# Source order in two mirrored halves, with running scans in place of one-hot sums, in a two-layer graph network

**Profiler page.** The page is one execution under the profiler, slowest core; times in us unless marked ns, Lnnn a source line. Parts: engine busy times, 40 slices in busy tenths (PEclk is TensorE's granted clock), DMA queues, the critical chain, the costliest instruction groups (busy, mean ns, idle before and its releaser), DMA issues.

```text
span 4505.0 us, 45696 instructions
## 1 busy us (share of the span) xinstructions
PE 1796.4 (40%) x9368; PEld 1312.6 (29%) x9368; DVE 2094.2 (46%) x5231; ACT 1041.5 (23%) x2227; POOL 2583.5 (57%) x2495
## 2 busy tenths in 40 slices
PE   1000011110049204620014554458787587865632
PEld 0000011110049103520002222247543485434532
DVE  6675366666633002347536666584211832117332
ACT  0132122221025001123213333302343033430110
POOL 0277777777777667767777777400475004750377
PEclk9999999997579555555555555595687956879555
DMA  0132122221120000013213333221100211002233
GB/s 13 41 108 85 40 70 71 72 73 27 53 65 0 2 0 10 22 51 108 87 46 98 102 95 101 75 60 27 34 6 4 59 30 32 6 5 58 52 94 79
DMA packets 336857, 232.12 MB, mean 52 GB/s; under 512 B 230914, under 2 KB 258930, under 8 KB 336818
## 3 DMA queue, kind: packets, MB, share of 16 engines
q1 hardware_dynamic: 260018, 190.94, 14.9%
q0 software_dynamic: 76800, 40.77, 4.8%
HBM read 158.11 MB, written 85.29 MB: 54 GB/s over the span
## 4 chain that ended last, share of the span: by engine, by line
POOL 17%; PE 14%; issue 11%; DVE 8%; DVEq 3%; DMA 1%; ACT 1%; POOLq 0%; SPq 0%; ACTq 0%
POOL big L839 9%; POOL small_v L1488 4%; PE bank L1204 4%; POOL out L846 4%; PE bank L741 3%; DVE den L1030 3%; PE bank L1167 2%; PE bank L1163 2%; PE bank L1174 2%; PE bank L1158 1%; DVEq L302 1%; DVE big L315 1%; DVE big L303 1%; DVE XC L438 1%; DVE dstat L301 1%
## 5 line engine op out<-in xcount | busy, mean ns | idle before, releaser
L839 POOL DMA_INDIRECT big<-layer_rows,pos_i x400 | 401.3, 1003 | 733.9 <-SPq L899 612.7
L412 POOL DMA_INDIRECT G<-x_after_layer,idx_s x400 | 423.8, 1060 | 163.8 <-issue 117.5
L412 POOL DMA_INDIRECT G<-in_x,idx_s x400 | 423.4, 1059 | 128.2 <-issue 125.5
L846 POOL DMA_INDIRECT out<-G,idx_s x200 | 201.9, 1009 | 272.7 <-DVEq L994 211.3
L1204 PE MATMUL bank<-VS,den 128*128 128x64 f32 x1200 | 272.7, 423 | 175.8 <-DVE VS L977 175.4
L748 PE MATMUL bank<-ident,VS 128*128 128x128 f32 x100 | 34.4, 447 | 761.1 <-DVE VS L591 761.1
L1488 POOL DMA_INDIRECT small_v<-dst_float,small_i x200 | 280.2, 1401 | 76.7 <-issue 76.7
L1204 PEld LDWEIGHTS bank<-VS,den 128*128 128x128 f32 x1200 | 261.4, 330 | 187.1 <-DVE VS L977 94.7
L1158 PE MATMUL bank<-ident,XC 128*128 128x128 f32 x200 | 55.8, 434 | 652.4 <-DVEq L927 652.4
L948 DVE COPY G<-big 128x256 f32 x100 | 29.8, 298 | 472.0 <-DMA big<-layer_rows,pos_i 472.0
L1488 POOL DMA_INDIRECT small_v<-position_of,small_i x200 | 210.1, 1051 | 67.6 <-issue 67.6
(11 more groups left out here) (302 smaller groups left out, 4824.2 us busy)
## 6 DMA issues: line engine op xcount, KB each, us to landing
den<-tile_nodes SPq DMA_DIRECT2D x100, 256.0 KB, 3.6
den<-in_x SPq DMA_DIRECT2D x96, 256.0 KB, 2.7
x_after_layer<-den SPq DMA_DIRECT2D x96, 256.0 KB, 2.1
den<-row_of_far_degree SPq DMA_DIRECT2D x150, 128.0 KB, 2.9
big<-x_after_layer SPq DMA_DIRECT2D x50, 256.0 KB, 3.7
out<-big SPq DMA_DIRECT2D x50, 256.0 KB, 2.1
layer_rows<-TS SPq DMA_DIRECT2D x100, 126.0 KB
den<-layer_rows SPq DMA_DIRECT2D x100, 126.0 KB
```

The lines of the kernel that those rows point to most:

```text
L412: g.indirect_dma_start(G[:, b, k, d, :], None, table, bass.IndirectOffsetOnAxis(ap=idx_s[:, b, d, k:k + 1], axis=0), bounds_check=top, oob ...
L839: g.indirect_dma_start(big1[:, t, :], None, xt_d[l - 1], bass.IndirectOffsetOnAxis(ap=pos_i[:, t:t + 1], axis=0), bounds_check=top, oob_is ...
L846: g.indirect_dma_start(out, bass.IndirectOffsetOnAxis(ap=idx_s[:, b, 0, k:k + 1], axis=0), G[:, b, k, 0, :], None, bounds_check=top, oob_i ...
```

**Old kernel.**

| | before |
|---|---|
| median time | 4509.28 us |
| profiled execution, its span | 4506.83 us, 4505.0 us |
| mean granted TensorE clock (share of full speed) | 0.716 |
| GpSimd busy | 2583.5 us (57%) |
| VectorE busy | 2094.2 us (46%) |
| PE busy, weight loads busy | 1796.4 us, 1312.6 us |
| ACT busy | 1041.5 us (23%) |

**Task.**

```python
h = relu(layernorm(x)); x = x + L0(h, ...)      # softmax over edges by dst, 4 heads, twice
h = relu(layernorm(x))
out = h
for l in range(3):
    f1 = relu(h[row] @ nb_W[l] + nb_b[l]);  f2 = relu(h[col] @ self_W[l] + self_b[l])
    g  = relu(concat([f1, f2], 1) @ att1_W[l] + att1_b[l])
    mask   = clip(sigmoid((g @ att2_W[l] + att2_b[l])[:, 0]) * 1.5 - 0.45, 0, 1)
    rowsum = segment_sum(mask, row, n) + 1e-6
    d      = clip(rowsum ** -0.5, 0, 10)
    h      = segment_sum((mask * d[row] * d[col])[:, None] * h[col], row, n)
    out    = out + h
x = x + out
```

**Modification.** The source order gets 196 tiles of 128 edges, 49 chunks, in two mirrored halves: features of one half's edges lie on 64 partitions, of the other's on the other 64. Its sums become one running scan along edges (`tensor_tensor_scan`, restarted where the node changes), forward per chunk, and before the next round a reverse scan by maximum that hands the total to all edges of a node. Lookup, weighing, scan and turning back run in one loop over chunks, with one weighing product per chunk of four tiles; the passes for ends, carries and equality matrices go. The carry of degrees goes through small matmuls in place of DMAs. Lists of single-column indirect DMAs use indices and targets in place, without staging copies. The new loops are unrolled. The layer-0 code and the number of rows fetched per tile stay.

The core of the diff:

```diff
--- before.py
+++ after.py
...
+T1 = 196
+SL1 = T1 * P
+RB1 = SL1 // 256
+NC1 = T1 // C
...
+        def staged(n, stages):
+
+            for i in range(n + max(lag for lag, _ in stages)):
+                for lag, fn in stages:
+                    if 0 <= i - lag < n:
+                        fn(i - lag)
...
+        def ring_need(use, i):
+            k = i % RING
+            return (16 * C) * (use * len(range(k, NC1, RING)) + i // RING + 1)
+
+        def ahead(g, use, order, issue):
+
+            for i, c in enumerate(order):
+                landed = signal(f"ring{i % RING}")
+                if i >= RING:
+                    g.wait_ge(landed, ring_need(use, i - RING))
+                for u in range(C * c, C * c + C):
+                    issue(u).then_inc(landed, 16)
...
+        def L1_pool(g, top):
+
+            ahead(g, USE_POS, FORWARD, lambda u: g.indirect_dma_start(
+                DCc[:, u:u + 1], None, pos_d, bass.IndirectOffsetOnAxis(ap=far_i[1][:, u:u + 1], axis=0), bounds_check=top, oob_is_err=False))
+            ahead_done(g, USE_POS)
+            g.sem_inc(signal("pos_in"), 1)
+            for c in range(NC1):
+                b = c % 2
+                if c >= 2:
+                    g.wait_ge(signal("h_base"), c - 1)
+                for k in range(C):
+                    for d, ix in enumerate((own_i[1], far_i[1])):
+                        grp, u = d * C + k, tile_of(c, k)
+                        g.indirect_dma_start(G[:, b, grp // 2, grp % 2, :], None, x1_d, bass.IndirectOffsetOnAxis(ap=ix[:, u:u + 1], axis=0),
+                                             bounds_check=top, oob_is_err=False).then_inc(signal(f"h_in{b}"), 16)
+            g.wait_ge(signal("pos_split"), 1)
+            for c in range(NC1):
+                g.wait_ge(signal("z_done"), c + 1)
+                g.memset(far[:, C * c:C * c + C, :], 0.0)
             g.drain()
-            g.tensor_copy(steps, steps_i)
-            narrow(3 * T // 2, far_i[1], small_v1, gather_from=pos_d, into=pos_i)
-            g.sem_inc(signal("pos_in"), 1)
-            gather_pair(g, top, "h", x1_d)
-            g.wait_ge(signal("pos_split"), 1)
+            for l in range(1, LAYERS):
+                g.wait_ge(signal("table"), l)
+                ahead(g, USE_POS + l, REVERSED, lambda u, l=l: g.indirect_dma_start(
+                    far[:, tile_of(u // C, u % C), :], None, xt_d[l - 1], bass.IndirectOffsetOnAxis(ap=pos_i[:, u:u + 1], axis=0), bounds_check=top, oob_is_err=False))
+            for c in range(NC1):
+                b = c % 2
+                g.wait_ge(signal("q2_fin"), c + 1)
+                for k in range(C):
+                    u = tile_of(c, k)
+                    g.indirect_dma_start(out, bass.IndirectOffsetOnAxis(ap=scat_i[1][:, u:u + 1], axis=0), SUM[b][:, k, :], None,
+                                         bounds_check=top, oob_is_err=False).then_inc(signal(f"f_out{b}"), 16)
+            for b in range(2):
+                g.wait_ge(signal(f"f_out{b}"), 16 * C * len(range(b, NC1, 2)))
...
                 rowsum_dve(v, l)
+                aggregate_dve(v, l)
+                if l < 2:
+                    v.wait_ge(signal("s_bt"), NC1 * (l + 1))
...
+                        v.tensor_tensor_scan(ownT[:, lo:hi][:, ::-1], sameB[:, lo + 1:hi + 1][:, ::-1], ownT[:, lo:hi][:, ::-1],
+                                             ownT[:, hi:hi + 1] if c < NC1 - 1 else 0.0, ALU.mult, ALU.max).then_inc(signal("h_own"), 1)
...
-                def value(tag, V_, done, sig, more=0):
-                    def fn(c, b, j, l=l):
-                        if not early(c):
-                            v.wait_ge(signal(done), c + (l * NCH + more - 1))
-                        v.tensor_tensor(VS[:, b], big1[:, tiles(c), :], bc(V_[:, tiles(c)], F), ALU.mult).then_inc(signal(sig), 1)
-                    return fn
-                pipelined(v, [(0, value("p", VAL0, "m_fl", "p_v", NCH))])
-                carry_dve(v, "m", l + 1)
-                v.wait_ge(signal("m_carried"), 64 * (l + 2))
-                stages = [(0, value("q", VAL1, "q_sum", "q_v"))]
...
+        def aggregate_dve(v, l):
+
+            def hot(c):
+                v.wait_ge(signal(f"o_ids{c % 2}"), half_need(c % 2, l, c))
+                if c >= 2:
+                    v.wait_ge(signal("o_mm"), l * NC1 + c - 1)
+                v.tensor_scalar(OH[c % 2], RB[c % 2], row_of[:, 0:1], None, ALU.is_equal).then_inc(signal("o_hot"), 1)
+
+            def select(c):
+                b = c % 2
+                v.wait_ge(signal("o_mm"), l * NC1 + c + 1)
+                for k in range(C):
+                    u = C * c + k
+                    v.scalar_tensor_tensor(PICK[k], steps[:, :], far_c[:, u:u + 1], bank[2 + 2 * b + k // 2][:, (k % 2) * 256:(k % 2) * 256 + 256],
+                                           ALU.is_equal, ALU.mult, accum_out=DCc[:, u:u + 1])
+                v.drain()
+                v.tensor_tensor(VAL1[:, C * c:C * c + C], DCc[:, C * c:C * c + C], VAL0[:, C * c:C * c + C], ALU.mult).then_inc(signal("o_val"), 1)
+                if c >= 2:
+                    v.wait_ge(signal("z_t"), l * NC1 + c - 1)
+                v.drain()
+                v.tensor_tensor(by_pair(Z[b]), by_pair(far[:, C * c:C * c + C, :]), bc(VAL1[:, C * c:C * c + C].rearrange("p (h q) -> p q h", h=2), F), ALU.mult).then_inc(signal("z_done"), 1)
+
+            def scan(c):
+                lo, hi = 2 * P * c, 2 * P * (c + 1)
+                if c:
+                    v.wait_ge(signal("s_scan"), l * NC1 + c)
+                v.wait_ge(signal("z_t"), l * NC1 + c + 1)
+                v.tensor_tensor_scan(ownT[:, lo:hi], sameB[:, lo:hi], bank[c % 2][:, 0:256], ownT[:, lo - 1:lo] if c else 0.0, ALU.mult, ALU.add).then_inc(signal("s_scan"), 1)
+                if c == NC1 - 1:
+                    v.drain().then_inc(signal("s_last"), 1)
+                    v.wait_ge(signal("s_swap"), l + 1)
+                    v.scalar_tensor_tensor(ownT[:, hi - 1:hi], bank[6][:, 480:481], crossB[:, 0:1], ownT[:, hi - 1:hi], ALU.mult, ALU.add)
+                    v.drain().then_inc(signal("s_last"), 1)
+
+            def final(c):
+                b, d = c % 2, c % 3
+                v.wait_ge(signal(f"q2_ld{d}"), 48 * (c // 3 + 1))
+                v.tensor_tensor(LR[d][1], LR[d][1], LR[d][2], ALU.add)
+                v.wait_ge(signal("s_bt"), l * NC1 + c + 1)
+                if c >= 2:
+                    v.wait_ge(signal(f"f_out{b}"), 16 * C * (c // 2))
+                v.tensor_tensor(SUM[b], bank[6 + b][:, 0:256].rearrange("p (k f) -> p k f", f=F), LR[d][0], ALU.add)
+                v.drain()
+                v.tensor_tensor(by_pair(SUM[b]), by_pair(SUM[b]), by_half(LR[d][1]), ALU.add).then_inc(signal("q2_fin"), 1)
+            staged(NC1, [(0, hot), (1, select), (3, scan)] + ([(4, final)] if l == 2 else []))
...
+                def turn(i, l=l, order=order):
+                    c, b = order[i], i % 2
+                    if l or i >= 2:
+                        pe.wait_ge(signal("h_e1"), l * NC1 + i - 1)
+                    if l == 0:
+                        pe.wait_ge(signal("h_xc"), c + 1)
+                        for q in range(4):
+                            ins = pe.transpose(bank[b][:, q * P:(q + 1) * P], flat8(XC, b)[:, q * P:(q + 1) * P], ident[:, :])
+                    else:
+                        pe.wait_ge(signal(f"ring{i % RING}"), ring_need(USE_POS + l, i))
+                        for q in range(2):
+                            ins = pe.transpose(bank[b][:, (2 + q) * P:(3 + q) * P], far[:, C * c + 2 * q:C * c + 2 * q + 2, :].rearrange("p h f -> p (h f)"), ident[:, :])
+                    ins.then_inc(signal("h_t"), 1)
+
+                def m1(i, l=l, order=order):
+                    c, b = order[i], i % 2
+                    pe.wait_ge(signal("h_e1"), l * NC1 + i + 1)
+                    if l:
+                        pe.wait_ge(signal("h_own"), (l - 1) * NC1 + i + 1)
+                    if l or i >= 2:
+                        pe.wait_ge(signal("h_e2"), l * NC1 + i - 1)
+                    pe.matmul(bank[2 + b][:, 0:256], wb[:, 0, l, :], ownT[:, 256 * c:256 * c + 256], start=True, stop=True)
+                    pe.matmul(bank[2 + b][:, 256:512], wb[:, 1, l, :], FT[b], start=True, stop=True).then_inc(signal("h_m1"), 1)
...
+                def bring(c, l=l):
+                    b = c % 2
+                    pe.wait_ge(signal("o_hot"), l * NC1 + c + 1)
+                    if c >= 2:
+                        pe.wait_ge(signal("o_val"), l * NC1 + c - 1)
...
+                def turn_z(c, l=l):
+                    b = c % 2
+                    pe.wait_ge(signal("z_done"), l * NC1 + c + 1)
+                    if c >= 2:
+                        pe.wait_ge(signal("s_scan"), l * NC1 + c - 1)
+                    for q in range(2):
```

(191 more changed lines are left out.)

645 lines of the change are left out of this document (263 added, 382 removed).

**After the run.** Run time went down by 11.9%.

The changed kernel takes 3969.51 us (median of four, 3967.36 to 3974.61) against 4508.62 us: a ratio of 0.8807, 95% interval 0.8791 to 0.8822. The forecast was 4165 us with a range of 4080 to 4260: the direction was right, and the gain, 539 us, was more than half as large again as forecast (344 us).

A forecast was written before the change was run, and what follows sets the result against it. Bounds: GpSimd's indirect DMAs through round 0's gathers, then each layer 1 round's chain from gather to store. Savings of 60 (lists, row gather, setup) + 10 (later gathers) + 110 (rounds 0, 1) + 165 (round 2) = 345 us give 4165 us, range 4080 to 4260.

The forecast's parts named there:

- the row gather: Round 0's gather of rows: dropping waits on staged indices and 8 DMAs saves about 35 us.
- the gathers between rounds: Gathers before rounds 1 and 2: each drops from 261 to about 256 us, 10 us together.
- The bound: New loop of sums in layer 1: bound by VectorE, at 4.1 us per chunk.
- The feared way to a slower kernel: Fused loop, all three rounds: VectorE-PE round trips at some 9 us per chunk, about 4800 us; slower had chance 0.03.
- The forecast for round 2: Round 2: scatter and sums run together, 300 instead of about 480 us, so 165 to 180 us less.
- First step that failed: Loop of sums, rounds 0 and 1: VectorE takes 4.1 us per chunk, times 49 is 202 us per round.
- The scan's 0.70 us: Scan of 256 columns in each chunk of the new loop: 0.70 us, scaled from 0.57 for 199.
- Degrees and tail: Around the new loop: 35 us, making 237 us per round, 55 us less in each of two rounds.
- Second step that failed: Three single-column lists: dropping staging copies saves 35 us; new setup costs 10 us.

**Why the prediction had the direction and missed the size.**

The two traces differ by 532 us of span where 345 us were forecast. Of the missing 187 us, 102 us lie in the sums of rounds 0 and 1, 80 us in the three single-column lists and the setup, 20 us in the row gather and round 2; the gathers between rounds took 15 us of it back.

**The main cause of the gain** is the work behind each round's lookup. Before, a round of layer 1 weighed its rows twice and ran two matmul passes with a carry between them, 156 us in round 0 (62 and 94 us), of which PE was busy 136 us, at a granted clock of 0.50 (1.2 GHz). The running scan does the same sums in one loop on VectorE: with the fused loop cut into a lookup and a loop of sums (4068.1 us in all), the sums took 58 us and a few us of tail in place of 156, with PE at a granted clock of 0.61, so a higher clock is not the reason. What the unrolled loops gave by themselves was not run; with PE busy 136 of the 156 us, little of that was idle time that they could have saved. Together with shorter degrees (31 to 15 us in round 0) rounds 0 and 1 lost 110 and 100 us. Round 2 lost 176 us, and of this 93 us hang on the scatter running beside the lookup: with the loops cut apart it took that much longer. So the three rounds gave 386 us of 532 us of span. The lists of indirect DMAs gave 106 us; the direct lists alone, put into the kernel before, made it 84 us faster (4424.5 us against 4508.7 us). The row gather gave 41 us.

**What held.** The bound was named rightly: VectorE is busy 154 of the 168 us of round 0's loop, and three added products per chunk in rounds 0 and 1 made the kernel 93 us slower (4062.9 us). The feared way to a slower kernel, round trips between VectorE and PE of some 9 us per chunk, did not come: in the fused loop a chunk takes 3.26 us, and VectorE waits for PE some 3 us per round in front of the selections. The forecast for round 2 held too: 300 us for degrees, loop and scatter forecast, 305 us measured. It is bound by GpSimd, with 196 scatters 1.32 us apart, so the mis-sized VectorE work did not matter there.

**First step that failed: VectorE's time per chunk of 4.1 us, 202 us per round.** It was the sum of instruction durations, with 0.48 + 0.08 us for a selection and its accumulator read. The durations were right, but successive instructions overlap: selections start 0.40 us apart, a product costs 0.34 of its 0.43 us, the accumulator read nothing. A chunk takes 3.26 us, 160 us per round, 42 us less in each of two rounds. (The scan's 0.70 us is a slip too: 0.57 us for 199 columns, scaled to 256, gives 0.73, and it measured 0.74; its step is 0.66 us.) The Trainium skill's page "VectorE: DVE Perf Modes" (section "The DRAIN you can't avoid") says that after each operation the pipeline empties before the next one starts, but that a next operation that is not held starts earlier; this trace agrees with the second half, with 0.40 us from start to start of instructions of 0.48 us. The kernel before had shown it: 50 chunks of four selections and a comparison took 106 us, 2.1 us each with waits, where the durations of its rows add up to 2.36 us. Degrees and tail were set at 35 us; they took about 23 us in round 0 (15 + 8) and 33 us in round 1 (24 + 9, counted from the last far row as the forecast did), 14 us less in all. With twice 42 us that is 98 of the 102 us.

**Second step that failed: 35 us for the three single-column lists, less 10 us for new setup.** The stretch with these lists lost 106 us. The forecast went by the DMA rows and the issue time beside them, and that time did fall by 31 us (211.7 to 180.8 us). The missing part stood in other rows of the trace before, the copies between blocks of 20 DMAs, 84 us in busy and idle time, nearly all of which went. Dropping the staging alone in the kernel before gave 84 us as well, in part by chance: there 29 us of issue time went too, and about as much came back in longer DMA instructions and waits. The new setup cost 1 us up to the first list, not 10.

**Smaller terms.** The row gather gained 41 us, near the 35 forecast; by the traces, a wait for staged indices of 46.3 us went, the time of the DMAs themselves fell by 5 us (423.8 to 418.6 us, with 8 fewer), and 7 us were given back in issue time (124.1 us against 117.5). This was read from the two traces and not run by itself. The gathers between rounds did not shrink: 264 us each against 262 and 261, though the lists have four DMAs fewer, for a reason told below; the forecast was 10 us less for the two together. Round 2, from its last far rows to the end, took 179 us less, where the sum had used the lower end of its own 165 to 180 us.

**What to carry to other kernels.**

Size a loop on VectorE by the steps between starts in a timeline, or by a measured loop divided by its turns, not by the mean durations of a table: durations of successive instructions overlap, and a turn was 10% shorter than their sum in the old lookup, waits included, and 20% shorter in the new loop. When a serial list of DMAs bounds a stretch, measure the stretch from its first DMA to the next list's first, and read every group on that engine; here the larger gaps lay in front of the small copies and not in the DMA rows. Cutting a fused loop apart tells what the fusion is worth: it was worth 6 us where one engine bounds both halves, and 93 us where it lets two engines work at once.

**What the runs showed of the hardware that was not expected.**

A scan on VectorE holds back the indirect DMAs that GpSimd issues. In the timeline of the kernel before (start us, duration us), with scans over 3150 columns in layer 0:

```profile
1079.89 6.71 DVE L536 TENSOR_TENSOR_SCAN regs<-regs 64x3150 f32<-64x3150 f32 x1
1080.13 7.28 POOL L1488 DMA_INDIRECT small_v<-dst_float,small_i  x1 [0.31 <-issue]
1086.53 6.68 DVE L537 TENSOR_TENSOR_SCAN den<-regs 64x3150 f32<-64x3150 f32 x1
1087.72 6.31 POOL L1488 DMA_INDIRECT small_v<-dst_float,small_i  x1 [0.30 <-issue]
```

Each DMA instruction, about 1.00 us otherwise, ends some 0.8 us after the scan beside it. This is half of the reason why the list that reads dst has a mean of 1.40 us per DMA before and 1.43 us after, where the others have 0.99 to 1.12 us. Its 200 DMAs before take 80 us above 1.00 us each; 39 us of that lie beside these long scans, and nearly all the rest beside other VectorE instructions over two tensors in SBUF (a DMA of 1.71 us beside a product of 1.23 us). The new reverse scans of 0.75 us do the same on a smaller scale, here at the start of the gather after round 0 and near its end:

```profile
2955.33 10.85 DVE L1038 TENSOR_TENSOR_SCAN big<-regs,big 128x256 f32<-128x256 bf16 x13
2956.35 1.38 POOL L902 DMA_INDIRECT big<-layer_rows,pos_i  x1 [0.31 <-issue]
...
3189.73 1.00 POOL L902 DMA_INDIRECT big<-layer_rows,pos_i  x1 [0.30 <-issue]
```

Beside the scans all but the first two of the gather's DMA instructions take 1.38 us, and 1.00 us once the scans have ended. The mean rose from 1.003 to 1.041 us, some 7 us over 196 DMAs, and that cost the gathers between rounds what four fewer DMAs had saved. The scans of the fused loop, with one input in PSUM, hold too: in round 2 a scatter that starts 0.1 to 0.3 us before such a scan ends 0.20 us after it, at up to 1.23 us in place of 0.98. All this is read from the timelines; no run moved a scan by itself.

The Trainium skill's page "SBUF — State Buffer" (section "SBUF: two separate sides") tells of such a hold: VectorE and GpSimd share a pair of ports that one of them has for a whole instruction; VectorE takes it in a mode that copies of fp32 use, in which GpSimd cannot write its descriptors, or with two inputs in SBUF, against a GpSimd instruction that reads SBUF. The long scans here have two inputs in SBUF, and the trace agrees, with 7.28 us in place of 1.00; that the port is the reason no run here tested.
